# Clamp by pairwise maximum, gelu products and queries ahead in their slots, six gated rounds as two threes

### What does this kernel compute?

```python
for i in range(DEPTH):                      # 6 layers, run twice
    x = attn_layer(shift_tokens(x), Wqkv[i], q_scale[i], k_scale[i], Wo[i]) + x
    x = ffn_layer(shift_tokens(x), ln_g[i], ln_b[i], W1[i], b1[i], W2[i], b2[i]) + x

# attn_layer: 16 heads of 64, windows of 32 queries that see 64 keys
q = l2norm(q) * qs                          # t / maximum(norm(t), 1e-12)
k = l2norm(k) * ksc
# rotary tables on q and k, then
sim = einsum(bq, bk2) * 8.0                 # masked, softmax, times values
# ffn_layer: layer norm, then
a, gate = split(xn @ W1 + b1)               # 341 hidden features each
out = a * gelu(gate) @ W2 + b2
```

### What does the change do?

The sums of squares go into one column of a pair whose other column holds the floor, and a maximum over the pair takes the place of the two-sided clamp; the ceiling is gone. The six gated rounds become three in slot GATED_AT and three in the next, with a load of the gelu table and one of the exp and ln table around each three; the down product and the addition move one slot on, and the down product now stands ahead of prob_major. The products of a round (hidden) stand on VectorE in the same slot as the round, ahead of the sums of squares. In the slot behind a three, ScalarE copies queries and keys ahead of outputs and exponentials. On TensorE the product that writes the mask into s_ps stands ahead of the projection of the values, in every slot.

```diff
--- before.py
+++ after.py
@@ -33,7 +33,6 @@
 QK_SCALE = 8.0
 SQUARE_SCALE = 256.0
 SQUARE_FLOOR = 1e-24 * SQUARE_SCALE ** 2
-SQUARE_CEIL = 2.0 ** 64
 EPS = 1e-5
 MASKED = -1e30
 ONE, DMA_ONE = 1, 16
@@ -41,8 +40,8 @@
 HS = SEQ // 2
 
 
-MEAN_AT, VAR_AT, SPREAD_AT, NORM_AT, GATED_AT, DOWN_AT, ADD_AT = 3, 4, 6, 7, 8, 9, 10
-TAIL = UPS + 3
+MEAN_AT, VAR_AT, SPREAD_AT, NORM_AT, GATED_AT, DOWN_AT, ADD_AT = 3, 4, 6, 7, 8, 10, 11
+TAIL = UPS + 4
 
 
 def rotary_base():
@@ -116,7 +115,7 @@
         mac_fd = [rotated[:, s, 0, :, :].rearrange("p h d -> p (h d)") for s in range(SEQS)]
         mac_sq = [rotated[:, s, 1, :, :].rearrange("p h d -> p (h d)") for s in range(SEQS)]
         ss = [sb(f"ss{h}", [P, 2 * UH]) for h in range(2)]
-        ss_raw = sb("ss_raw", [P, 2 * UH])
+        ss_floor = sb("ss_floor", [P, 2 * UH, 2])
         ss_log = sb("ss_log", [P, 2 * UH])
         guess = [sb(f"guess{h}", [P, 2 * UH]) for h in range(2)]
         three = sb("three", [P, 2 * UH])
@@ -261,6 +260,13 @@
             it = (n - at) // UPS - 1
             return it if (n - at) % UPS == 0 and p * SEQS * DEPTH <= it < (p + 1) * SEQS * DEPTH else None
 
+        def gated_of(p, n):
+
+            for k in range(2):
+                if (it := ffn_of(p, n, GATED_AT + k)) is not None:
+                    return it, k * NCH
+            return None
+
         def staged_for(p, n, at):
 
             it = n // UPS + 1
@@ -384,6 +390,7 @@
                 nc.gpsimd.memset(vtail[h][:, :, :], 0.0).then_inc(zeros_ready, 1)
                 nc.gpsimd.memset(kt[h][:, :, :], 0.0).then_inc(zeros_ready, 1)
             nc.gpsimd.memset(three[:, :], 3.0)
+            nc.gpsimd.memset(ss_floor[:, :, :], SQUARE_FLOOR)
             nc.gpsimd.memset(mean_mat[:, :], 1.0 / P).then_inc(zeros_ready, 1)
             nc.gpsimd.memset(minus_half[:, :], -0.5).then_inc(zeros_ready, 1)
             nc.gpsimd.memset(xs[:, 0:1], 0.0).then_inc(zeros_ready, 1)
@@ -585,9 +592,9 @@
                 act.wait_ge(gated_ps, ONE + 2 * NCH * it)
                 nc.scalar.activation(fn_hi[:, :], fd[:, :], ACT.Identity, bias=vecs[:, l, 1:2]).then_inc(fn_hi_ready, 1)
 
-            def gates(it):
+            def gates(it, first):
                 l = it // SEQS % DEPTH
-                for i in range(2 * NCH):
+                for i in range(first, first + NCH):
                     j, (_, m) = i // 2, CHUNKS[i // 2]
                     k = 2 * NCH * it + i
                     act.wait_ge(gated_ps, ONE + k + 1)
@@ -605,11 +612,15 @@
                 act.wait_ge(zeros_ready, 8)
                 tokens_high(p * SEQS * DEPTH)
                 for n in slots(p):
+                    after_gated = gated_of(p, n - 1) is not None
+                    if live(p, n) and after_gated:
+                        queries(n)
+                        keys(n)
                     if live(p, n - 2):
                         outputs(n - 2)
                     if live(p, n - 1):
                         exps(n - 1)
-                    if live(p, n):
+                    if live(p, n) and not after_gated:
                         queries(n)
                         keys(n)
                     if live(p, n + 2):
@@ -631,9 +642,9 @@
                         centred(it)
                     if (it := ffn_of(p, n, NORM_AT)) is not None:
                         normed_high(it)
-                    if (it := ffn_of(p, n, GATED_AT)) is not None:
+                    if (part := gated_of(p, n)) is not None:
                         nc.scalar.preload_act_table_set("gelu_and_others")
-                        gates(it)
+                        gates(*part)
                         nc.scalar.preload_act_table_set("natural_log_exp_and_others")
                 if p == 0:
                     for s in range(SEQS):
@@ -705,10 +716,10 @@
                 h = U % 2
                 dve.wait_ge(sq_ready, ONE + U + 1)
                 dve.wait_ge(ss_ready, ONE + U)
-                nc.vector.tensor_reduce(ss_raw[:, :], sq[:, :, :], AX_X, ALU.add).then_inc(summed, 1)
+                nc.vector.tensor_reduce(ss_floor[:, :, 0], sq[:, :, :], AX_X, ALU.add).then_inc(summed, 1)
                 dve.wait_ge(summed, ONE + U + 1)
                 dve.wait_ge(rn_ready, ONE + max(0, U - 1))
-                nc.vector.tensor_scalar(ss[h][:, :], ss_raw[:, :], SQUARE_FLOOR, SQUARE_CEIL, ALU.max, ALU.min).then_inc(ss_ready, 1)
+                nc.vector.tensor_reduce(ss[h][:, :], ss_floor[:, :, :], AX_X, ALU.max).then_inc(ss_ready, 1)
 
             def row_maxima(U):
                 dve.wait_ge(s_ready, ONE + U + 1)
@@ -755,9 +766,9 @@
                 nc.vector.scalar_tensor_tensor(fn_lo[:, :], fd[:, :], vecs[:, l, 1:2], fn_hi[:, :].bitcast(F32), ALU.add, ALU.subtract
                                                ).then_inc(fn_split, 1)
 
-            def hidden(it):
+            def hidden(it, first):
                 l = it // SEQS % DEPTH
-                for i in range(2 * NCH):
+                for i in range(first, first + NCH):
                     j, (_, m) = i // 2, CHUNKS[i // 2]
                     half = slice((i % 2) * HS, (i % 2 + 1) * HS)
                     dve.wait_ge(gate_ready, ONE + 2 * NCH * it + i + 1)
@@ -775,8 +786,6 @@
                 macaron_ln(2 * p * SEQS)
                 tokens_low(p * SEQS * DEPTH)
                 for n in slots(p):
-                    if (it := ffn_of(p, n, GATED_AT + 1)) is not None:
-                        hidden(it)
                     if live(p, n - 1):
                         prob_sums(n - 1)
                     if (it := staged_for(p, n, 2)) is not None:
@@ -796,6 +805,8 @@
                     if live(p, n):
                         row_maxima(n)
                         differences(n)
+                    if (part := gated_of(p, n)) is not None:
+                        hidden(*part)
                     if live(p, n + 2):
                         square_sums(n + 2)
 
@@ -874,8 +885,8 @@
                     pe.wait_ge(y_added, ONE + U - 2)
                 else:
                     pe.wait_ge(vn_ready, ONE + U)
-                if (it := ffn_of(p, U - 1, GATED_AT)) is not None:
-                    pe.wait_ge(hid_ready, ONE + 2 * NCH * it + 5)
+                if (part := gated_of(p, U - 1)) is not None:
+                    pe.wait_ge(hid_ready, ONE + 2 * NCH * part[0] + part[1] + 2)
                 for a in range(PAIRS):
                     last = nc.tensor.transpose(tr0[:, a * P:(a + 1) * P],
                                                rot_c[h][:, 0, 2 * a:2 * a + 2, :].rearrange("p h d -> p (h d)"), ident[:, :])
@@ -887,18 +898,21 @@
                     pe.wait_ge(pt_ready, ONE + U - 1)
                 else:
                     pe.wait_ge(kt_ready, ONE + U)
-                if (it := ffn_of(p, U - 1, GATED_AT)) is not None:
-                    pe.wait_ge(hid_ready, ONE + 2 * NCH * (it + 1))
+                if (part := gated_of(p, U - 1)) is not None:
+                    pe.wait_ge(hid_ready, ONE + 2 * NCH * part[0] + part[1] + 3)
                 for a in range(PAIRS):
                     last = nc.tensor.transpose(tr1[:, a * P:(a + 1) * P],
                                                rot_c[h][:, 1, 2 * a:2 * a + 2, :].rearrange("p h d -> p (h d)"), ident[:, :])
                 last.then_inc(ktp_ready, 1)
 
+            def mask_scores(U):
+                pe.wait_ge(dif_ready, ONE + U)
+                nc.tensor.matmul(s_ps[:, :], ident16[:, :],
+                                 mask[:, min(U // 2 % TPS, 1), :].unsqueeze(1).to_broadcast([P, PAIRS, 2 * KEYS]),
+                                 start=True, stop=False, skip_group_check=True)
+
             def scores(U):
                 h, t = U % 2, U // 2 % TPS
-                pe.wait_ge(dif_ready, ONE + U)
-                nc.tensor.matmul(s_ps[:, :], ident16[:, :], mask[:, min(t, 1), :].unsqueeze(1).to_broadcast([P, PAIRS, 2 * KEYS]),
-                                 start=True, stop=False, skip_group_check=True)
                 pe.wait_ge(kt_ready, ONE + U + 1)
                 for a in range(PAIRS):
                     for gg in range(2):
@@ -973,18 +987,18 @@
                                             start=True, stop=True)
                 last.then_inc(frb_ready, 1)
 
-            def gated(p, n, it):
+            def gated(p, n, it, first):
                 pe.wait_ge(fn_split, ONE + it + 1)
                 pe.wait_ge(w1_split, ONE + it // SEQS + 1)
-                for i in range(2 * NCH):
+                for i in range(first, first + NCH):
                     c, m = CHUNKS[i // 2]
                     half = slice((i % 2) * HS, (i % 2 + 1) * HS)
-                    if i == 1:
+                    if i >= NCH:
+                        pe.wait_ge(hid_ready, ONE + 2 * NCH * it + i - NCH + 1)
+                    if i % NCH == 1:
                         pe.wait_ge(y_added, ONE + min(n - 1, (p + 1) * UPP))
-                    if i == 2:
+                    if i % NCH == 2:
```

(16 more changed lines are left out.)

### Where does the old version spend its time?

One profiled execution on the slowest core, in us unless ns is written; L12 is line 12 of the kernel. 1 busy time (PEld: TensorE's weight loads), 2 busy tenths in 40 slices (PEclk: granted clock), 3 DMA queues, 4 the chain that ended last, 5 costly groups with the idle time before them and its releaser, 6 DMA issues.

```text
span 3691.5 us, 149928 instructions
## 1 busy us (share of the span) xinstructions
PE 3335.8 (90%) x63806; PEld 2687.6 (73%) x63806; DVE 2987.8 (81%) x4403; ACT 2192.6 (59%) x4154; POOL 2604.2 (71%) x2893
## 2 busy tenths in 40 slices
PE   6999999999999999999779899999999999999997
PEld 4777777777777777777667777777777777777775
DVE  5888888888888888888558888888888888888874
ACT  4665666666666665666436656666666666666664
POOL 5877776777677777777348677767776777777763
PEclk8999999999999999999979999999999999999998
DMA  2211211221221221121112112112212212211111
GB/s 79 68 49 52 65 49 49 59 58 44 61 58 47 57 59 50 55 57 48 28 29 67 51 51 64 50 50 58 58 44 61 58 47 61 56 50 46 50 38 38
DMA packets 117856, 195.41 MB, mean 53 GB/s; under 512 B 23756, under 2 KB 36552, under 8 KB 117192
## 3 DMA queue, kind: packets, MB, share of 16 engines
q1 hardware_dynamic: 117192, 185.82, 18.5%
HBM read 33.71 MB, written 1.05 MB: 9 GB/s over the span
## 4 chain that ended last, share of the span: by engine, by line
PE 52%; DVE 15%; issue 15%; ACT 12%; POOL 6%; DVEq 0%; ACTq 0%; POOLq 0%
PE o_ps L939 7%; PE tr L954 7%; PE s_ps L910 5%; PE tr L923 5%; DVE ss_raw L708 4%; ACT qt L543 4%; PE f_ps L1000 4%; DVE rotated L701 3%; POOL prob L425 3%; PE qk_ps L853 3%; ACT sq L527 3%; PE qk_ps L855 3%; PE qk_ps L854 3%; PE tr L880 3%; DVE row_max L715 2%
## 5 line engine op out<-in xcount | busy, mean ns | idle before, releaser
L419 POOL TENSOR_TENSOR rotated<-rotated 128x1024 f32<-128x1024 f32 x384 | 914.9, 2383 | 23.0 <-DVE rotated L701 23.0
L425 POOL TENSOR_TENSOR prob<-prob,rden 128x512 f32<-128x512 f32 x384 | 434.6, 1132 | 630.1 <-DVE rden L733 630.1
L448 POOL TENSOR_TENSOR rotated<-rotated,rn 128x1024 f32<-128x1024 f32 x384 | 730.8, 1903 | 30.3 <-POOL rn L440 0.2
L695 DVE TENSOR_TENSOR rotated<-qk_ps,rot 128x1024 f32<-128x1024 f32 x384 | 468.4, 1220 | 326.2 <-ACT sq L527 325.7
L543 ACT ACTIVATE qt<-tr 128x512 f32<-128x512 f32 x384 | 229.7, 598 | 441.4 <-PE tr L880 441.4
L701 DVE TENSOR_TENSOR rotated<-qk_ps,rot 128x512 f32<-128x512 f32 x768 | 490.7, 680 | 0.0
L711 DVE TENSOR_SCALAR ss<-ss_raw 128x16 f32<-128x16 f32 x384 | 468.4, 1220 | 13.3
L708 DVE TENSOR_REDUCE ss_raw<-sq 128x16 f32<-128x1024 f32 x384 | 463.9, 1208 | 0.0
L567 ACT ACTIVATE pt<-tr 128x512 f32<-128x512 f32 x384 | 229.5, 598 | 330.8 <-PE tr L923 330.8
L910 PEld LDWEIGHTS s_ps<-kt,qt 64*32 64x32 f32 x24576 | 359.5, 107 | 87.1 <-issue 87.1
L910 PE MATMUL s_ps<-kt,qt 64*32 64x64 f32 x24576 | 421.5, 218 | 0.0
(11 more groups left out here) (150 smaller groups left out, 7222.2 us busy)
## 6 DMA issues: line engine op xcount, KB each, us to landing
vs<-vn SPq DMA_DIRECT2D x384, 192.0 KB
vs<-vtail SPq DMA_DIRECT2D x384, 64.0 KB, 2.4
vtail<-vn SPq DMA_DIRECT2D x384, 64.0 KB, 2.2
staging<-layer_wqkv_dram SPq DMA_DIRECT2D x72, 256.0 KB, 3.5
wo<-layer_wo_dram SPq DMA_DIRECT2D x12, 512.0 KB, 4.5
xs<-xa SPq DMA_DIRECT2D x48, 128.0 KB, 2.3
fs<-xa SPq DMA_DIRECT2D x48, 128.0 KB, 2.5
xs<-xa SPq DMA_DIRECT2D x48, 127.8 KB, 2.4
```

Of the source, the lines that this page charges most:

```text
L419: nc.gpsimd.tensor_tensor(rot_c[h], rot_c[h], rot_s[h], ALU.add).then_inc(rot_added, 1)
L425: nc.gpsimd.tensor_tensor(prob[h][:, :, :], prob[h][:, :, :], rden[h][:, :].unsqueeze(2).to_broadcast([P, 2 * PAIRS, KEYS]), ALU.mult).the ...
L448: nc.gpsimd.tensor_tensor(folded, folded, rn[:, :].unsqueeze(2).to_broadcast([P, 2 * UH, DH]), ALU.mult).then_inc(qkn_ready, 1)
L695: nc.vector.tensor_tensor(rot_c[h], src, part(0, 0, DH), ALU.mult)
```

### How long did it take before?

| | before |
|---|---|
| median of 3 (lowest to highest) | 3688.31 us (3687.0 to 3690.43) |
| profiled execution's own time | 3693.28 us |
| its span in the profile | 3691.5 us |
| mean granted TensorE clock | 0.986 |
| TensorE matmul busy | 3335.8 us, 90% |
| TensorE weight load busy | 2687.6 us, 73% |
| VectorE busy | 2987.8 us, 81% |
| GpSimd busy | 2604.2 us, 71% |
| ScalarE busy | 2192.6 us, 59% |
| VectorE, clamp of the sums (L711) | 468.4 us busy, 384 times |
| chain that ended last | TensorE 52%, VectorE 15%, issue 15%, ScalarE 12%, GpSimd 6% |

### Did it help?

| | before | after |
|---|---|---|
| median | 3688.43 us (3687.0 to 3690.43) | 3562.22 us (3558.39 to 3564.93) |
| span of the profiled execution | 3691.5 us | 3559.8 us |
| mean granted TensorE clock | 0.986 | 0.984 |
| TensorE matmul busy | 3335.8 us | 3327.6 us |
| VectorE busy | 2987.8 us | 2635.1 us |

A forecast was written before the change was run, and what follows sets the result against it. TensorE, busy for 3335.8 of 3691.5 us, was taken to bound the steady part. Gains of 75 + 80 + 39 + 30 less 50 made 174 us, with slack about 190: 3500 us, range 3420 to 3570.

The forecast's parts named there:

- queries ahead: ScalarE copying queries and keys first behind a three: about 30 us off TensorE's longest waits for qt.
- The clamp's term: VectorE's held-up clamp of the sums of squares, replaced: about 75 of TensorE's 93 us of waits for prob go.
- the split: Gated rounds, three a slot, fit the three banks: TensorE's 38.9 us of waits for hid go.
- The mask product's term: TensorE's 0.23 us mask product moves into the wait for qt, 384 times: about 80 us gained.
- The late prob: Exponentials behind queries and keys on ScalarE: prob late 1 to 2 us once or twice an FFN, about 50 us back.
- The strongest way to slower: Cross-engine latency loses first gains, table loads lie bare, 123 us against mask's 80: 3730 us; slower by over 0.2%: 0.05.
- 16 us of slack: Slack expected elsewhere in the kernel, raising the forecast gain from 174 to about 190 us.

### Why the time fell by 126 us, and which steps of the prediction held

**The cause.** Most of the gain is the clamp of the sums of squares, which is the maximum over a pair now. With this alone changed the kernel before took 3587.56 us, 104 of the 126 us. With the mask product moved ahead as well it took 3538.01 us, 50 us less still. The rest of the change, the six gated rounds as two threes and queries ahead behind them, takes 24 us back: the whole change takes 3562.22 us.

**What held the clamp.** I read from the spread of its durations (174 to 2426 ns on 16 elements) that the clamp was held up, probably by GpSimd. The trace of before bears that out. GpSimd and VectorE, start us, us, line:

```profile
999.59 2.39 POOL L419 TENSOR_TENSOR rotated<-rotated 128x1024 f32<-128x1024 f32 x1
```

```profile
1000.99 1.03 DVE L711 TENSOR_SCALAR ss<-ss_raw 128x16 f32<-128x16 f32 x1
1001.93 0.47 DVE L764 SCALAR_TENSOR_TENSOR hid<-f_ps,vecs,gate 128x256 f32<-128x256 f32 x1
```

GpSimd's addition ends at 999.59 + 2.39 = 1001.98 and the clamp at 1000.99 + 1.03 = 1002.02. Of the 384 clamps, 380 took over 0.3 us, and every one of the 380 ended within 0.06 us behind the end of a GpSimd instruction (median 0.031 us); of the 384 sums just ahead of them (L708) 9 ended so. The maximum over pairs, with the same GpSimd work beside it, took 185 to 189 ns each time. The Trainium skill says why in its page "SBUF — State Buffer", section "Who interferes with whom": a tensor_scalar can enter a mode in which it needs the port pair that GpSimd uses as well, and then whoever comes second "fully blocks", while a tensor_reduce never contends on trn2. Both halves agree with this trace, by those 31 ns and by the 185 to 189 ns; the ports themselves no run here shows.

**How it delayed TensorE.** The sums of the softmax (den) stand behind the clamp in VectorE's list, and the scaled prob comes after them. Before, start us, us:

```profile
1048.61 0.63 ACT L553 ACTIVATE prob<-prob 128x512 f32<-128x512 f32 x1
...
1049.74 2.42 DVE L711 TENSOR_SCALAR ss<-ss_raw 128x16 f32<-128x16 f32 x1
1052.08 0.67 DVE L730 TENSOR_REDUCE den<-prob 128x8 f32<-128x512 f32 x1
...
1053.07 1.04 POOL L425 TENSOR_TENSOR prob<-prob,rden 128x512 f32<-128x512 f32 x1 [0.94 <-DVE rden L733]
```

The exponential was done at 1049.24 us, and its sums began 2.84 us later, as the clamp ended. With the clamp alone changed TensorE's wait for prob fell from 93.2 to 26.3 us.

**The clamp's term was too small, as its second effect was booked elsewhere.** I gave it 75 us of the wait for prob; 66.9 us went with the clamp alone. But I gave the 38.9 us that the gated rounds waited for hid to the split into threes. They were the clamp's too: in the rows around 1001 us the first product of the rounds (L764) stands behind the held clamp and started only as it ended, though its gelu had been done since 1000.65 us, and with the clamp alone changed the wait at the matmul fell to 2.1 us. So the split had next to nothing left to save there. What I took for a lack of buffers was a queue in VectorE's list.

**The mask product's term was too large.** I said that the 0.23 us of the product that writes the mask would vanish into the wait for qt 384 times, 80 us. The wait for qt did fall, by 92 us on top of the clamp and by 94 us within the whole change, but the time by only 50 us, and by 44 us (the kernel after takes 3606.14 us with this product alone put back). In each case the wait for prob grew, by 29 and by 40 us. Where prob is what the slot waits for, earlier work of TensorE only makes it wait sooner.

**The split was forecast as a gain and was a loss; this is the step that failed.** I expected prob to be late by 1 to 2 us once or twice an FFN, 50 us back, and 39 + 30 us gained by the split and by queries ahead, 19 us net in its favour. It is 24 us net against it, measured against the kernel with clamp and mask product alone. Most of the 43 us between is the wait for hid, 39 us in the sum, of which the clamp had left 3. The late prob itself was seen in kind: it came to 69.8 us in the slot behind the first three, 1.45 us an FFN, and not 50; behind the second three the down product (2.77 us on the chain) stands ahead of the transposes of prob and no wait for prob is left. The wait for qt fell by 43 us, and not 30.

The late prob is the price of queries ahead. With the exponentials ahead of the queries again, prob's wait fell from 125 to 54 us, but the wait for qt came up from 9 to 95 us, and the kernel took 3575.88 us. So for two threes queries ahead looks like the better order, by 8 to 14 us, though the intervals of the two ratios overlap. In either order something behind a group of gelus and its table load on ScalarE is late: qt by about 0.9 us for each group (43.2 us for the one group of six, 43.3 and 43.2 for the two threes), or prob by 1.45 us. Two groups have two such tails, of which the down product hides one where queries go first.

**The strongest way to slower did not come true.** It had the first gains lost and the two added table loads lying bare, 123 us. The gains reached the end, 153 us with clamp and mask product alone. With all four loads of an FFN taken out of the kernel after, and an identity with bias in gelu's place, it took 3560.71 us, 1.5 us less than with them, though ScalarE was 248 us less busy. The load behind a three ends at 967.46 us and the copy of qt starts at 967.53 us, just as the transposes that it waits for are done. But that holds only where the queries go first. With the exponentials first, ScalarE's work behind the load had been ready since 966.71 us, the load ran from 968.99 to 970.27 us, and qt was copied 0.99 us after its transposes. From these rows I estimate that without the load the copy of the outputs and the exponential (1.01 us from start to start of the next) would fit into its 1.28 us, and that neither qt nor prob would be late. So the tail that the split pays twice may well be the table load; no run took the loads out in that order, and this stays open.

**The sum.** 75 + 80 + 39 + 30 - 50, and 16 us of slack on top, made 190 us, and 126 us came. Measured in the order clamp, mask product, the rest: 104 + 50 - 24, with 3 us between the medians of before of the runs that are compared. The clamp gave 29 us more than its term and the mask product 30 us less; that they cancel is luck. The 64 us that are missing are, to within rounding, the split (43 us), the 16 us of slack, which did not show (busy TensorE time and clock hardly moved: 8 us less; 0.986 to 0.984), and those 3 us.

### What carries over to other kernels?

A tiny VectorE instruction whose durations spread by a factor of ten, as here, is probably held up by something: lay its ends beside the ends of GpSimd's instructions, and put a form in its place that does not meet them. Then book to it every wait behind it in the same list, also those that look like a lack of buffers, before a second change is meant to cure them. Idle time that is filled in one wait comes back in the next where another chain holds the slot (here 50 of 92 us were kept), and a block that is cut in two pays its tail twice. The table load here was hidden where the work behind it was not ready yet, and stood in the way where that work was ready: look at what stands behind a load before its price is taken as nothing.

### What did the runs show that I had not expected?

A ScalarE table load cost 1.28 us and little more. In the kernel after, all 194 loads took 1283 ns; one began at 966.18 us, 0.01 us behind the last gelu. In the kernel with exponentials first one ended at 970.27 us and the copy behind it, whose input was ready, began at 970.28 us. The Trainium skill, in "ScalarE: Activation LUTs", section "What ACT_TABLE_LOAD costs", gives 1283 ns for the load, as here, and a drain of about 1380 ns with it; no such time stands between these instructions, and here the measurement decides.

The worth of one instruction depends on what stands around it: the same clamp was worth 104 us in the kernel before, and 70 us in the kernel after, where the gated products stand ahead of it.
